# Two layers of graph attention in fp32: the third and fourth attention tiles turned together, and the copies behind them taken earlier

**Trace summary.** The page is one execution under the profiler, slowest core; times in us unless marked ns, Lnnn a source line. Parts: engine busy times, 40 slices in busy tenths (PEclk is TensorE's granted clock), DMA queues, the critical chain, the costliest instruction groups (busy, mean ns, idle before and its releaser), DMA issues.

```text
span 521.4 us, 10263 instructions
## 1 busy us (share of the span) xinstructions
PE 499.2 (96%) x3547; PEld 464.5 (89%) x3547; DVE 391.1 (75%) x989; ACT 355.5 (68%) x707; POOL 312.5 (60%) x469
## 2 busy tenths in 40 slices
PE   4687999999999999999999999999999999999996
PEld 4587998989989898998989899998989999898985
DVE  4575787877778877777888777878877776867655
ACT  3556858677785866778586767858676785947642
POOL 2232774839477483938658393865839384573924
PEclk9987999999999999999999999999999999999999
DMA  8101011020201002020200202020020101001011
GB/s 287 36 1 40 2 47 36 3 80 2 82 1 51 32 2 82 1 82 1 60 23 2 82 2 82 0 73 12 1 81 2 41 2 40 2 1 41 2 41 41
DMA packets 18590, 19.54 MB, mean 37 GB/s; under 512 B 614, under 2 KB 18026, under 8 KB 18538
## 3 DMA queue, kind: packets, MB, share of 16 engines
q1 hardware_dynamic: 18538, 18.88, 11.4%
HBM read 10.49 MB, written 8.39 MB: 36 GB/s over the span
## 4 chain that ended last, share of the span: by engine, by line
PE 90%; ACT 3%; DVE 3%; POOL 1%; issue 1%; DMA 1%; DVEq 0%; ACTq 0%; POOLq 0%
PE ps_C L739 9%; PE ps_C L735 9%; PE ps_C L740 8%; PE ps_D L740 8%; PE ps_D L739 8%; PE ps_D L735 8%; PE ps_A L753 5%; PE ps_A L735 4%; PE ps_A L739 4%; PE ps_A L740 4%; PE ps_B L762 3%; PE ps_A L838 3%; PE ps_A L839 3%; PE ps_A L844 3%; PE ps_C L828 3%; PE ps_B L740 2%
## 5 line engine op out<-in xcount | busy, mean ns | idle before, releaser
L265 POOL TENSOR_SCALAR att<-att,row_inv 128x512 f32<-128x512 f32 x64 | 44.7, 698 | 134.9 <-DVE row_inv L530 134.9
L273 POOL TENSOR_TENSOR rel_lo<-rel,rel_hi 128x512 fp32r<-128x512 f32 x64 | 81.4, 1302 | 7.7 <-ACT rel_hi L393 7.6
L739 PE MATMUL ps_C<-h_lo,attT_hi 128*128 128x256 f32 x256 | 66.6, 293 | 0.1
L740 PE MATMUL ps_C<-h_hi,attT_lo 128*128 128x256 f32 x256 | 63.9, 280 | 0.0
L337 ACT ACTIVATE g<-x1p,bias,rstd 128x256 f32<-128x256 f32 x64 | 34.8, 591 | 40.7 <-POOL bias L253 40.7
L740 PE MATMUL ps_D<-v_hi,rel_lo 128*128 128x256 f32 x240 | 60.2, 283 | 0.0
L739 PE MATMUL ps_D<-v_lo,rel_hi 128*128 128x256 f32 x240 | 60.1, 283 | 0.0
L365 ACT ACTIVATE att<-e,minus_max 128x512 f32<-128x512 f32 x64 | 46.4, 725 | 16.6 <-DVE minus_max L524 16.6
L534 DVE TENSOR_TENSOR attT_lo<-ps_A,attT_hi 128x512 fp32r<-128x512 f32 x64 | 42.6, 686 | 15.6 <-ACT attT_hi L370 15.6
L739 PEld LDWEIGHTS ps_C<-h_lo,attT_hi 128*128 128x128 f32 x256 | 48.1, 188 | 2.5 <-DVE attT_lo L534 0.3
L740 PEld LDWEIGHTS ps_C<-h_hi,attT_lo 128*128 128x128 f32 x256 | 48.3, 189 | 0.0
(11 more groups left out here) (138 smaller groups left out, 1547.7 us busy)
## 6 DMA issues: line engine op xcount, KB each, us to landing
x_sb<-in_x SPq DMA_DIRECT2D x16, 512.0 KB, 4.7
out<-y_out SPq DMA_DIRECT2D x15, 512.0 KB, 3.2
adj_sb<-in_adj SPq DMA_DIRECT2D x1, 1024.0 KB, 8.2
out<-y_out SPq DMA_DIRECT2D x2, 256.0 KB, 2.2
w_stage<-in_L_gnn_W SPq DMA_DIRECT2D x1, 256.0 KB
w_stage<-in_L_gnn_Wv SPq DMA_DIRECT2D x1, 256.0 KB, 5.6
w_stage<-in_L_gnn_Wq SPq DMA_DIRECT2D x1, 256.0 KB, 5.1
w_stage<-in_L_gnn_Wk SPq DMA_DIRECT2D x1, 256.0 KB, 5.9
```

The lines of the kernel that those rows point to most:

```text
L265: pool.tensor_scalar(att[:, t, :], att[:, t, :], row_inv[:, t:t + 1], 1.0, ALU.mult, ALU.mult).then_inc(scaled[t], 1)
L273: pool.tensor_tensor(rel_lo[:, t, :], rel[:, t, :], rel_hi[:, t, :].bitcast(F32), ALU.subtract).then_inc(rel_lo_done[t], 1)
L739: pe.matmul(dst, lhs[k][0], rhs[k][1], start=False, stop=False)
L740: mm = pe.matmul(dst, lhs[k][1], rhs[k][0], start=False, stop=k == n - 1)
```

**Old kernel.**

- time, median of 3 runs: 522.04 us (521.8 to 524.07)
- the profiled execution's own time: 523.2 us
- its span: 521.4 us
- TensorE busy (PE): 499.2 us, 96%
- its weight loads (PEld): 464.5 us, 89%
- VectorE busy (DVE): 391.1 us, 75%
- ScalarE busy (ACT): 355.5 us, 68%
- GpSimd busy (POOL): 312.5 us, 60%
- chain of waits that ended last: PE 90%, ACT 3%, DVE 3%, POOL 1%
- mean granted TensorE clock: 0.99 of full speed

**Computes.**

```python
def layer0(x, W, a, beta, mask):
    h = einsum('bnc,cf->bnf', x, W)
    s1, s2 = h @ a[:F], h @ a[F:]
    e = leaky_relu(s1[:, :, None] + s2[:, None, :], 0.2) * mask
    att = softmax(e, axis=2)
    return elu(einsum('bij,bjf->bif', att, h) + beta * h)

def layer1(x, adj, Wq, Wk, Wv):
    q, k, v = x @ Wq.T, x @ Wk.T, x @ Wv.T
    rel = adj.T * einsum('bnd,bmd->bnm', q, k)
    rel = rel / norm(rel, axis=2, keepdims=True)
    return einsum('bnm,bmd->bnd', rel, v)

x = x + layer0(relu(layernorm(x)), W, a, beta, adj)
x = x + layer1(relu(layernorm(x)), adj, Wq, Wk, Wv)
```

**Patch.** TensorE turns att tile 3 right behind att tile 2, both between y tile 0 and y tile 1, where tile 3 stood between y tiles 1 and 2. ScalarE makes `attT_hi` tiles 0 and 1 ahead of `rel_hi` tile 2 instead of behind it, and `attT_hi` tile 3 ahead of the exponential of the first half of y. VectorE makes `attT_lo` tile 3 ahead of the first half's `elu_min`. No instruction is added or removed.

```diff
@@ ScalarE
             def step(last, cur, nxt, later, coming):
+                if cur:
+                    upper_attT(0, cur)
+                    upper_attT(1, cur)
                 if last:
                     upper_rel(2, last)
                     if last.final:
                         square(2, last)
-                if cur:
-                    upper_attT(0, cur)
-                    upper_attT(1, cur)
-                if last:
                     upper_rel(3, last)
                     if last.final:
                         square(3, last)
@@
                 if cur:
+                    upper_attT(3, cur)
                     exp_of_y(0, cur)
-                    upper_attT(3, cur)
                 if last and not last.final:
                     square(2, last)
                     square(3, last)
@@ VectorE
                 if cur:
                     lower_attT(2, cur)
+                    lower_attT(3, cur)
                     elu_min(0, cur)
-                    lower_attT(3, cur)
                     elu_max(0, cur)
                     statistics1(0, cur)
                     elu_min(1, cur)
@@ TensorE
                 if cur:
                     y_tile(0, cur)
                     turn_att(2, cur)
+                    turn_att(3, cur)
                     y_tile(1, cur)
-                    turn_att(3, cur)
                     y_tile(2, cur)
                     y_tile(3, cur)
```

**Estimate beforehand.** TensorE, busy for 96% of the span, was taken to bound the kernel, so only gaps around the y stage could go: 1.1 us at y tile 3 plus 0.5 us in the last graph, some 1.6 us, giving 520.4 us (518.8 to 522.4).

**Outcome.** Faster: a run takes 0.96% less time than it did.

| | before | after |
|---|---|---|
| time, median | 521.92 us (520.76 to 524.07, 6 runs) | 516.88 us (516.46 to 518.65, 6 runs) |
| ratio | | 0.9904, 95% interval 0.988 to 0.9928 |
| span of the profiled execution | 521.4 us | 516.9 us |
| its own time | 523.2 us | 518.65 us |

The change made the kernel 5.0 us (1.0%) faster.

The account below looks back on a forecast made before the run.

Parts of the forecast that it names:

- the second gap comes once, in the step of the last graph: Last graph only, no h0 to turn: TensorE waits 0.72 us for attT_hi behind three rel_hi copies; about 0.5 us saved.
- The term for y tile 3: y tile 3, every graph: h_lo products wait for the fourth attT_lo tile; 0.07 us goes, 16 x 0.07 = 1.1 us.
- the earlier turn: Turn ahead of y tile 1: ScalarE and VectorE have the fourth attT_lo tile ready about 1 us before y tile 3.
- eight turns in a row: TensorE's turns of att: eight in a row need as long as two times four.
- The last graph: One of three rel_hi copies goes behind the attT copies there, giving back about 1.68 / 3 = 0.5 us.
- The slack elsewhere: GpSimd's sum ends before TensorE turns it; exponential of y tiles 0 and 1 comes 0.4 us later, statistics still in time.
- the strongest counter-case: Later exponential or rel_hi copies delay sum of squares or g; TensorE waits 16 x 0.25 = 4 us more, 526 us.

**Why the prediction was wrong.**

**The main cause of the gain.** In the kernel before, TensorE was held in 15 of the 16 graphs, not only in the last, by ScalarE's list: the copy of rel_hi tile 2 stood ahead of attT_hi tiles 0 and 1, so y tile 0 got its operands late. (In the first graph there is no rel to copy yet.) In the 14 middle graphs TensorE turns h0, the next graph's input, just ahead of y tile 0. This turn and y tile 0 took 2.56 us and take 2.30 us with the copies exchanged: 0.08 us of waiting for attT_hi ahead of the tile went, and 0.18 us inside it, where attT_lo tile 0, made from attT_hi, was wanted. A kernel with a second rel_hi copy (tile 3) put ahead of them as well took 531.24 us against 522.64 us, 0.59 us more per graph, where one copy takes 0.60 us (four take 2.28 us there, three 1.68 us): the wait follows ScalarE's order directly.

**The step that failed: "the second gap comes once, in the step of the last graph".** The prediction took the wait of y tile 0 for attT_hi for one of the last graph alone and put it at nothing in the others: 0.26 us in each of 14 graphs, 3.6 us. The list of waits of the kernel before shows it once (total in us, times, longest), and TensorE counted as 96% busy:

```profile
PE ps_C L735 <- ACT attT_hi L370: 0.7, 1, 0.7
```

Both are blind to the short waits. The middle stretch of 13 graphs shows how blind (columns: window, its length, busy time of PE, PEld, DVE, ACT and POOL, granted clock, share of DMA, GB/s). Before:

```profile
58.40:452.00 393.60, 393.52 (x2862) 367.77 (x2861) 309.36 (x786) 285.66 (x574) 253.61 (x374) 1.00 0.11 33
```

After:

```profile
59.21:448.20 388.99, 388.99 (x2861) 365.93 (x2860) 311.65 (x786) 285.53 (x574) 253.10 (x374) 1.00 0.11 34
```

TensorE counts as busy in 393.52 of 393.60 us, and still 4.6 us went out of this stretch. A transpose is shown with an end that reaches past the start of the next matmul, so a short wait behind it is covered. A 256-column matmul lasts 0.28 us in the rows and is followed by the next after 0.12 us. In the kernel with the longer wait, 0.25 us of 0.68 us stayed covered in this way. What does show a short wait is the distance from start to start of the same work, at two places or in two kernels. The turn of h0 took 0.87 us before, and the turn of g, the input of the second layer, 0.79 us in the same trace with as many transposes (the next product starts at 226.98 us):

```profile
226.19 1.04 PE L828 MATMUL ps_C<-ident,g 128*128 128x128 f32 x8
```

That row could have been compared before the forecast, but as a hint only: the turn of att tiles 0 and 1, eight transposes too, takes 0.87 us before and 0.88 after, and no run here shows why. In the same way y tile 0 took 1.69 us against 1.51 for y tile 1, which also follows a turn (213.69 to 215.20 us).

The Trainium skill, Perfetto Trace Analysis, section Identifying the Most-Contended Engine, says that the busy share of matmuls is no good measure of how near a kernel is to its limit, and that the share of the peak arithmetic rate and the busy share of the weight loads should be used. This trace agrees: the weight loads were busy for 367.77 / 393.60 = 93.4% of the stretch before and 365.93 / 388.99 = 94.1% after, while the matmuls stood at 100% in both.

**The term for y tile 3 was right.** 0.07 us per graph was forecast to go when attT tile 3 is made earlier, and y tile 3 fell from 1.50 to 1.44 us. attT_lo tile 3 was to be ready about 1 us ahead of it; it is ready 0.46 us ahead, which is enough. With only the copies of that tile moved ahead of exp and elu_min the period fell from 30.28 to 30.21 us. With the turn moved as well it fell to 30.18 us, and that kernel took 521.11 us against 522.64.

**That the earlier turn is what makes attT tile 3 early was wrong in its attribution.** With TensorE's list put back and all copies in the new order, the kernel took 517.80 us against 522.13 (ratio 0.9927, interval 0.9901 to 0.9954), and from the turn of h0 to the end of y tile 3 it takes the same 7.5 us as the changed kernel. The order of ScalarE's and VectorE's lists carries the gain. That eight turns in a row cost no more than two times four was right for the stretch as a whole: from the turn behind y tile 0 to the output it takes 5.19 us either way.

**The two parts need each other.** With only the attT_hi copies of tiles 0 and 1 moved ahead of rel_hi tile 2 the kernel took 520.85 us against 522.64: 0.25 us was won at y tile 0, but 0.19 us lost again at y tile 3, since exp of y, itself waiting for attT_lo tile 2, still stood ahead of attT tile 3. The period was 30.18 us. With all of the change but these two copies (521.11 us) it was also 30.18 us. Each alone gives 0.10 us per graph, together they give 0.36 us. A sum over the parts, such as the prediction made, could not find the difference of 0.16 us.

**The last graph: right in mechanism, somewhat less in size.** 0.5 us, the length of one copy, was forecast for it; 0.38 us came, and of the wait of 0.72 us for attT_hi 0.34 us is left:

```profile
479.50 0.71 PE L734 MATMUL ps_C<-h_hi,attT_hi 128*128 128x256 f32 x4 [0.34 <-ACT attT_hi L370]
```

ScalarE now starts attT_hi 0.63 us behind the start of TensorE's turns of att (478.75 and 478.12 us), where it was 1.04 us (483.25 and 482.21). It starts 0.63 to 0.64 us behind them in every kernel here that has these copies first, so what is left is probably the time of the turn itself; no run tests that.

**The slack elsewhere was enough, and the strongest counter-case did not come.** It was that later exponentials or rel_hi copies make TensorE wait for g, at 526 us. The exponential of y tiles 0 and 1 was to come 0.4 us later; counted from the turn of h0 it came 0.18 us later (4.87 us behind it against 4.69). The slack shrank: the second half of g ended 0.20 us ahead of TensorE's turn of g and now ends 0.11 us behind the start of that turn, which takes 0.80 us and wants this half only in its second part. g and the sum of squares still come in time: behind the y stage all stretches of a middle graph take as long as before to 0.02 us.

From the traces the gain adds up to about 5.3 us: 0.26 us at y tile 0 in 14 graphs (3.6 us), some 0.06 us at y tile 3 in 15 graphs (0.9 us; the first graph had no such wait), 0.38 us in the last graph, and 0.3 us in one graph whose y tile 3 had taken 0.3 us longer than in the others, for a reason that no run here shows. 5.0 us were measured.

**What to carry to other kernels.**

On a saturated in-order engine, look for short waits that recur by comparing start-to-start times of like groups, not by the list of waits or the busy share; 0.26 us in 14 of 16 graphs was 0.7% of the time and stood in neither. Compare several groups, for one pair can mislead: the turn of att took 0.87 us with the change as without it. Where a wait shows once at the end of a pipeline, ask whether the same order of work hides a smaller one in every step. When one operand is made earlier, follow the list of the engine that makes it to the next operand, for the wait may only move there.

**What the runs showed of the hardware.**

The granted clock during the start differed between the two profiled executions: from 24 to 34 us its mean was 0.83 before and 0.66 after, which is 3.4 us longer at the lower level (1.2 GHz). In both, TensorE had mostly waited just before it fell: it was busy for none of the 2 us from 24 us on before, and for 1.48 of the 4 us from 22 us on after. In the profiled executions of the five further kernels the same 10 us had a mean between 0.65 and 1.00. The middle stretch of the kernel after begins at 59.21 us, 0.8 us later than the 58.40 us of the kernel before, although nothing was added. So a single profile's span can hide a part of a gain of this size; the middle, at full clock throughout, was used for the comparison.
